# Edge masks made inside the first attention layer, exponentials and weights by groups of five tiles, and a row of numbers held in PSUM

## Chip, cores and metric

One core of a Trainium2 chip runs the whole program. The metric is device time in microseconds of one execution; the times given are of executions on the same chip.

## What is computed

A graph of 3125 nodes with 64 features and 53,125 edges (25,000 random pairs in both directions and a loop at each node) goes through four residual layers, each followed by a layer norm:

```python
x = _layernorm(x + L0(x, src, dst, edge_attr_8))      # relu([x_src, x_dst, attr] W1 + b1) W2 + b2, summed by dst
x = _layernorm(x + L1(src, dst, edge_type_9, x))      # 9 relations both ways, mean over messages
x = _layernorm(x + L2(x, weight, src, dst, edge_type_16))   # 16 relations, summed by dst
x = _layernorm(x + L3(x, src, dst))                   # three attention layers
# one attention layer:
h = x @ W;  e = leaky_relu((h @ a_src)[src] + (h @ a_dst)[dst], 0.2)
ex = exp(e - segment_max(e, dst)[dst])
out = segment_sum(ex / segment_sum(ex, dst)[dst] * h[src], dst) + b
```

L3 adds a second loop at each node, and a pair of nodes can have several edges.

## The kernel before

Nodes are padded to 3200, in 25 blocks of 128 (BLOCKS); five blocks are a chunk (CHUNK).

L0 and L2 work on 110 groups of four edge tiles (GROUPS, GS). In L0, POOL gathers the source rows of a group with four indirect DMAs (`gathers`, L641) into a ring of 20 groups; the slot of a group comes free when DVE has made its messages (L1255), and so from the 21st group on each gather follows that. DVE makes two one-hot matrices of 4 x 128 columns per group by comparing the row of numbers 0 to 127 (`iota_bf`, bfloat16, in SBUF) with the node numbers: `hots` (L1201) for the destinations, used in L2 as well, and `src_hot` (L1239). ACT and DVE split the messages into three bfloat16 parts, PE sums them by destination (L1639), DVE adds the sums (L1232).

L2 does the same with rows of a table in device memory, and beside it counts the edges of each pair of nodes: the edges, sorted by pair of blocks, give one-hot matrices (L1346), PE multiplies them into ten 128 x 128 blocks of counts per group (`sum_pairs`, L1782 zeroes them, L1786 sums), ACT copies nine of them into a window in SBUF (L824) and DVE adds the first (L1364, L1368). A window is written to `pair_counts` in device memory.

Then `pair_counts` holds a dense 3200 x 3200 matrix of edge counts in 25 pieces of five blocks by five blocks (PIECE columns). The mask stage takes all 25 pieces in order: SP loads the piece (`counts_in`), DVE adds the loops on the diagonal (L1405, five pieces, which SP writes back) and compares with zero (L1407), PE turns 25 blocks (L1807) into banks 0 to 3 or 4 to 7 by turns, ACT and DVE scale the result to 0 or -1e30 (L836, L1395), SP writes it to `edge_mask` (`mask_out`).

Each attention layer n has a start and five chunks of destinations. At the start (all five chunks for n = 0, the last for the others): `turn_X` (L1831), `copy_XT_chunk` (L844), `make_h` (L1841), `copy_h_chunk` (L850), `columns` (L1418 to L1422), `turn_as` (L1849), `copy_as_row` (L856). Then `largest` (L1430), a search over all 3200 sources for one block of destinations: mask rows from `edge_mask` plus the row of source scores, its maximum going to `seg_max`. `dst_columns` (L1440), `turn_dst` and `copy_dst_rows` (L862) spread the destination scores of a chunk over the partitions. The chunk loop has 25 tiles, a tile being one block of sources by 640 destinations: `shift` on DVE (L1452), clamp and exponential on ACT (L884, L887), `weigh` with the counts on DVE (L1462), and two sums on PE (L1892, each shown as two matmuls). A ring of six tiles (TRING) holds the weights; `weigh` follows `shift` by four tiles (LAG). Between the tiles stand five `largest` of the next chunk, and from the second chunk on the division of the chunk before (`divide`, L1470 to L1476) and its part of the next layer's start. Each engine runs its instructions in the written order; semaphores are the only waits between them. SP loads the counts three pieces deep and the masks three pieces deep (SLABS), in one queue.

## Time and profile before

| | us |
|---|---|
| median of three runs (2831.59 to 2836.96) | 2831.89 |
| profiled execution | 2831.73 |
| its span, first to last instruction | 2829.7 |
| busy: DVE 77%, PE 60%, ACT 39%, PE weight loads 37%, POOL 35% | |
| mean granted TensorE clock | 0.670 of full |
| DMA: 260 MB, 92 GB/s over the span | |

Busy time is the time in which an engine has an instruction in work; the rest is waiting, and the releaser named beside an idle time is the engine or transfer that ended it. The shares are means over stages that differ, so a stage is read by itself. A matmul of 32-bit operands shows as two instructions. Where several instructions of one kind follow one another, the timeline merges them into one row with a count.

### The profile page before, as it was taken

To read this page: it belongs to the slowest core of one execution; us is meant where nothing else is said; L and a number is where in the kernel's file an instruction comes from. 1 tells how busy PE (TensorE), PEld (TensorE's weight loads), DVE (VectorE), ACT (ScalarE), POOL (GpSimd) and SP (SyncE) were. 2 spreads that over 40 slices of the span, in tenths; PEclk is the share of its full clock that TensorE was granted. 3 is DMA by queue.
4 is the path that set the end of the run, shared out by engine and by line. 5 is a ranking of instruction groups with operands and counts; after the bars stand their busy time and mean duration, and the time that the engine had idled before them with its cause. 6 is when DMAs were issued, how large, how long until landed. Compare 5 with 4: busy or idle time off the path is not lost.

```text
span 2829.7 us, 43471 instructions
## 1 busy us (share of the span) xinstructions
PE 1710.7 (60%) x11105; PEld 1059.3 (37%) x11160; DVE 2185.6 (77%) x5677; ACT 1090.6 (39%) x1850; POOL 983.4 (35%) x952
## 2 busy tenths in 40 slices
PE   2016888877788755445545444367674677736666
PEld 1004666655554334333333344223332333312222
DVE  4876888766565599889899832488887888978988
ACT  2001223322210233333333233266674666836666
POOL 4722777777622077777777000000000000000000
PEclk8555677755565855555565566577786777967888
DMA  4100111111100422222222288333333333333332
GB/s 113 29 8 11 31 32 32 32 30 30 25 1 0 189 73 96 72 91 76 83 84 86 92 300 297 134 116 121 131 114 119 119 116 119 114 137 118 139 106 58
DMA packets 106251, 259.99 MB, mean 92 GB/s; under 512 B 45142, under 2 KB 61207, under 8 KB 103199
## 3 DMA queue, kind: packets, MB, share of 16 engines
q1 hardware_dynamic: 77855, 228.41, 22.7%
q0 software_dynamic: 28160, 28.89, 4.8%
q8 instruction: 92, 1.51, 0.2%
q14 instruction: 144, 1.18, 0.1%
HBM read 179.30 MB, written 77.90 MB: 91 GB/s over the span
## 4 chain that ended last, share of the span: by engine, by line
DVE 40%; PE 28%; issue 12%; POOL 9%; DMA 4%; ACT 3%; DVEq 3%; SPq 1%; POOLq 0%; ACTq 0%
PE PS L1892 9%; DVE arena L1346 8%; DVE arena L1430 8%; DVE arena L1452 6%; POOL rows_ring L641 5%; DVE arena L1462 5%; PE PS L1745 3%; POOL nA L641 3%; DMA arena<-pair_counts 2%; DVE arena L1109 2%; PE PS L1680 2%; PE PS L1677 2%; DVE arena L1110 2%; PE PS L1762 2%; PE PS L1849 1%
## 5 line engine op out<-in xcount | busy, mean ns | idle before, releaser
L1892 PE MATMUL PS<-arena,node_h 128*65 128x320 f32 x1000 | 390.2, 536 | 195.3 <-DVE arena L1462 194.6
L884 ACT ACTIVATE arena<-arena,node_cols 128x640 f32<-128x640 f32 x375 | 309.3, 825 | 259.8 <-DVE arena L1452 259.2
L1346 DVE TENSOR_SCALAR arena<-iota_bf,arena 128x128 bf16<-128x128 bf16 x2200 | 386.1, 289 | 30.0 <-PE PS L1786 28.5
L1452 DVE SCALAR_TENSOR_TENSOR arena<-arena,node_cols 128x640 f32<-128x640 f32 x375 | 329.5, 881 | 95.1 <-PE PS L1892 81.6
L641 POOL DMA_INDIRECT rows_ring<-src_rows,idx_ring x260 | 286.4, 1101 | 177.0 <-DVE nB L1255 98.2
L641 POOL DMA_INDIRECT rows_ring<-rel_rows,idx_ring x260 | 261.5, 1006 | 147.0 <-issue 79.0
L1892 PEld LDWEIGHTS PS<-arena,node_h 128*65 128x65 f32 x1000 | 150.9, 167 | 415.9 <-DVE arena L1462 305.8
L1462 DVE TENSOR_TENSOR arena<-arena 128x640 f32<-128x640 f32 x375 | 306.0, 819 | 0.0
L887 ACT ACTIVATE arena<-arena 128x640 f32<-128x640 f32 x375 | 276.3, 737 | 11.9
L1430 DVE CUSTOM_DVE_ANT_0 arena<-arena 128x3200 bf16<-128x3200 bf16 x75 | 261.4, 3486 | 8.4 <-ACT arena L856 6.6
L1892 PE MATMUL PS<-arena 128*65 128x320 f32 x500 | 197.1, 542 | 94.8 <-DVE arena L1462 94.3
L1782 PE MATMUL PS<-zero_pairs,ident_bf 128*128 128x256 bf16 (+1 forms) x276 | 106.2, 504 | 236.8 <-issue 152.2
L773 ACT ACTIVATE hot_T<-PS 128x512 bf16<-128x512 bf16 x110 | 65.7, 597 | 388.9 <-PE PS L1648 388.9
L1635 PE MATMUL PS<-zero_bf,hot_ring 128*128 128x296 bf16 (+1 forms) x220 | 85.4, 388 | 167.1 <-DVE acc L1232 126.5
L1639 PE MATMUL PS<-xt_area,hot_ring 128*128 128x74 bf16 (+1 forms) x2640 | 180.3, 237 | 0.1
L1639 PEld LDWEIGHTS PS<-xt_area,hot_ring 128*128 128x128 bf16 x2640 | 164.5, 127 | 15.5
L1201 DVE TENSOR_TENSOR hot_ring<-iota_bf,node_loc_bf 128x512 bf16<-128x512 bf16 x220 | 150.3, 683 | 8.5 <-issue 8.5
L1892 PEld LDWEIGHTS PS<-arena 128*65 128x65 f32 x500 | 76.1, 168 | 202.6 <-DVE arena L1462 146.5
L641 POOL DMA_INDIRECT nA<-src_rows,idx_ring x120 | 131.6, 1097 | 36.6 <-issue 36.0
L824 ACT ACTIVATE arena<-PS 128x1152 f32 x110 | 123.1, 1119 | 49.2 <-PE PS L1786 48.7
L1680 PE MATMUL PS<-arena,hot_T 128*128 x1320 | 141.5, 226 | 0.0
L1677 PE MATMUL PS<-arena 24*128 24x64 bf16 x1320 | 137.4, 221 | 0.0
(294 smaller groups left out, 3016.4 us busy)
## 6 DMA issues: line engine op xcount, KB each, us to landing
arena<-pair_counts SPq DMA_DIRECT2D x100, 800.0 KB, 4.4
arena<-edge_mask SPq DMA_DIRECT2D x75, 800.0 KB, 6.0
pair_counts<-arena SPq DMA_DIRECT2D x22, 1600.0 KB
edge_mask<-arena SPq DMA_DIRECT2D x25, 800.0 KB, 5.0
rel_rows<-arena SPq DMA_DIRECT2D x25, 512.0 KB, 2.6
arena<-attr_parts SPq DMA_DIRECT2D x440, 6.0 KB
rows_ring<-src_rows,idx_ring POOLq DMA_INDIRECT x260
rows_ring<-rel_rows,idx_ring POOLq DMA_INDIRECT x260
```

The costliest lines, as they stand in the source:

```text
L641: pool.indirect_dma_start(row_slot(k)[:, s * F:(s + 1) * F], None, table, bass.IndirectOffsetOnAxis(ap=idx_ring[:, c:c + 1], axis=0))\
L884: A.activation(w_slot(t), w_slot(t), ACT.Relu, bias=node_col(n, 3)[:, b:b + 1])\
L887: A.activation(w_slot(t), w_slot(t), ACT.Exp, scale=-1.0).then_inc(S("gexp"), 1)
L1201: return V.tensor_tensor(hot_ring[:, k % HOTS * 512:(k % HOTS + 1) * 512].rearrange("p (s c) -> p s c", s=GS), iota_bf[:, 0:P].unsqueeze(1 ...
L1346: i = V.tensor_scalar(pair_hot(k, a)[:, s * P:(s + 1) * P], iota_bf[:, 0:P], index[:, ds(g * CSTEP + s, 1)], None, ALU.is_equal)
L1430: V.tensor_tensor_reduce(out=masked, in0=slab(mask_slabs, m, NP_), in1=as_rows[n % 2], op0=ALU.add, op1=ALU.max, scale=1.0, scalar=-3e38, ...
L1452: V.scalar_tensor_tensor(out=w_slot(t), in0=rows[:, CHUNK * P:], scalar=node_col(n, 2)[:, b:b + 1], in1=rows[:, 0:CHUNK * P], op0=ALU.min, ...
L1462: V.tensor_tensor(w_slot(t), w_slot(t), slab(count_slabs, m, PIECE)[:, b * CHUNK * P:(b + 1) * CHUNK * P], ALU.mult).then_inc(S("weighted" ...
L1639: i = T.matmul(PS[:, ds(slots[s] * w + b * 512, n_cols)], hot_ring[:, h:h + P], part(kk, a, n_cols)[:, s, :], start=False, stop=s == GS - ...
L1677: T.matmul(ps, attr_ring[0:24, e:e + P], w0_attr_parts[0:24, a * F:(a + 1) * F], start=a == 0, stop=False)
L1680: i = T.matmul(ps, hot_T[:, (kk % 2 * GS + s) * P:(kk % 2 * GS + s + 1) * P], q_parts[:, ds(bs[s] * (3 * F) + a * F, F)], start=False, sto ...
L1892: i = T.matmul(bank(c % 2 * 2 + half, 0, 320, F + 1), node_hs[n % 2][:, b * (F + 2):b * (F + 2) + F + 1], w_slot(t)[:, half * 320:(half + ...
```

## The change

Four parts.

1. *Masks.* The mask stage is gone. Pieces 0 to 4 are made in the start of the first attention layer, one beside each chunk; piece m + 5 is made in the chunk loop beside group m of its first four chunks (a group is five tiles). For a piece: SP loads the raw counts into one of two buffers (`raw_in`), DVE adds the diagonal and compares (`find_present`), PE turns the blocks into banks 4 to 7 (`turn_mask`), ACT and DVE scale (`scale_mask`), DVE searches the scaled piece where it lies (`largest_in_piece`, five searches of 640 columns; the five maxima of a block are reduced in `dst_columns`), and SP writes it out for the second and third layer. In DVE's queue the weighting of a group stands ahead of the scaling and the searches. The first layer loads no masks.
2. *Groups.* The ring holds three groups of five tiles (TRING = 15). Shift and clamp stay by tile; the exponential, the weighting and the wait of PE for weights are one for a group of 3200 columns. The search of layers two and three is one for each group of the first four chunks.
3. *Mask loads* of the second and third layer are issued eight pieces ahead (five before), ahead of the counts of their group.
4. *Row of numbers in PSUM, and the pair windows.* In L0, `hots` and `src_hot` compare a 32-bit copy of the row of numbers that stands in PSUM bank 7. In L2, eleven blocks instead of ten are zeroed, and ACT copies ten instead of nine.

The buffers that only L0 and L2 need and those that only attention needs now lie over one another (`late`).

```diff
-TRING = 6
-LAG = 4
+TRING = 3 * CHUNK
...
+        def w_group(m):
+            return w_ring[:, m % 3 * PIECE:(m % 3 + 1) * PIECE]
+        def raw(m):
+            return raw_counts[:, m % 2 * PIECE:(m % 2 + 1) * PIECE]
+        def staged(m):
+            return mask_stage[:, m % 2 * PIECE:(m % 2 + 1) * PIECE]
# SP
+            def raw_in(m):
+                reached(sp, S("present"), m - 1)
+                if m >= 2 and (m - 2) % (CHUNK + 1) == 0:
+                    sp.wait_ge(S("diagonal_out"), 16 * ((m - 2) // (CHUNK + 1) + 1))
+                sp.dma_start(raw(m), pair_counts[:, m * PIECE:(m + 1) * PIECE])\
+                    .then_inc(S(f"raw_in{m % 2}"), 16)
...
-            for m in range(BLOCKS):
...
-                counts_in(m, m, "present", m - SLABS + 1)
-                if m >= 2:
-                    mask_out(m - 2)
...
+            sp.wait_ge(S("added"), 2 * GROUPS)
+            raw_in(0)
+            for m in range(CHUNK):
+                raw_in(m + 1)
+                diagonal_out(m)
+                mask_out(m)
+            counts_in(0)
+            counts_in(1)
+            for g in range(BLOCKS):
+                m = g + CHUNK
+                if m + 1 < BLOCKS:
+                    raw_in(m + 1)
+                if m < BLOCKS:
+                    diagonal_out(m)
+                counts_in(g + 2)
+                if m < BLOCKS:
+                    mask_out(m)
...
+            for n in range(1, 3):
+                for m in range(SLABS, SLABS + CHUNK):
+                    mask_in(n * BLOCKS + m)
                 for m in range(BLOCKS):
-                    counts_in(BLOCKS * (n + 1) + m, m, "weighted", CHUNK * (BLOCKS * n + m - SLABS + 1))
-                    if m + CHUNK < BLOCKS:
-                        mask_in(n * BLOCKS + m + CHUNK)
+                    after = m + CHUNK + SLABS
+                    if after < BLOCKS or n < 2 and after < BLOCKS + SLABS:
+                        mask_in(n * BLOCKS + after)
+                    if n < 2 or m + 2 < BLOCKS:
+                        counts_in(BLOCKS * n + m + 2)
# ACT
-                    A.activation(window(super_parity(k, 2))[:, ds(at * P + P, (CSTEP - 1) * P)],
-                                 pair_sums(k - 2, 1), ACT.Copy).then_inc(S("pairs_copied"), 1)
+                    A.activation(window(super_parity(k, 2))[:, ds(at * P + P, CSTEP * P)],
+                                 pair_sums(k - 2, 1, CSTEP + 1), ACT.Copy).then_inc(S("pairs_copied"), 1)
...
+                    if n == 0:
+                        scale_mask(c)
...
+                    for q in range(CHUNK):
+                        m = (n * CHUNK + c) * CHUNK + q
+                        for b in range(q * CHUNK, (q + 1) * CHUNK):
+                            t = (n * CHUNK + c) * BLOCKS + b
+                            act.wait_ge(S("gshifted"), t + 1)
+                            A.activation(w_slot(t), w_slot(t), ACT.Relu, bias=node_col(n, 3)[:, b:b + 1])\
+                                .then_inc(S("gclamped"), 1)
+                        if n == 0 and c < CHUNK - 1:
+                            scale_mask(m + CHUNK)
+                        act.wait_ge(S("gclamped"), CHUNK * (m + 1))
+                        A.activation(w_group(m), w_group(m), ACT.Exp, scale=-1.0).then_inc(S("gexp"), 1)
+                        if c < CHUNK - 1 and q == 4:
                             copy_dst_rows(n, c + 1)
+                        if c and q == 1:
                             copy_out_T(n, c - 1)
                         if c and n < 2:
+                            if q == 2:
                                 copy_XT_chunk(n + 1, c - 1)
                                 copy_h_chunk(n + 1, c - 1)
+                            if q == 3:
                                 copy_as_row(n + 1, c - 1)
# DVE
+            link(V.tensor_copy(bank(7, 0, P), lane[:, :]))
+            def numbers(layer):
+                return bank(7, 0, P) if layer == "l0" else iota_bf[:, 0:P]
...
-                    iota_bf[:, 0:P].unsqueeze(1).to_broadcast([P, GS, P]),
+                    numbers(layer).unsqueeze(1).to_broadcast([P, GS, P]),
...
+            def largest_in_piece(m):
+                q = m % CHUNK
+                dve.wait_ge(S("mask_scaled_a"), m + 1)
+                dve.wait_ge(S("mask_scaled_v"), m + 1)
+                dve.wait_ge(S("gas_row"), q + 1)
+                reached(dve, S("masked"), m)
+                for b in range(CHUNK):
+                    w = slice(b * CHUNK * P, (b + 1) * CHUNK * P)
+                    at = BLOCKS + b * CHUNK + q
+                    i = V.tensor_tensor_reduce(out=masked[:, w], in0=staged(m)[:, w],
+                                               in1=as_rows[0][:, q * CHUNK * P:(q + 1) * CHUNK * P],
+                                               op0=ALU.add, op1=ALU.max, scale=1.0, scalar=-3e38,
+                                               accum_out=seg_max[:, at:at + 1])
+                i.then_inc(S("masked"), 1)
...
+                if t % CHUNK == 0:
+                    reached(dve, S("gsummed"), t - TRING + CHUNK)
...
+            def weigh(m):
+                dve.wait_ge(S("gexp"), m + 1)
+                dve.wait_ge(S(f"counts_in{m % SLABS}"), 16 * (m // SLABS + 1))
+                V.tensor_tensor(w_group(m), w_group(m), slab(count_slabs, m, PIECE), ALU.mult)\
+                    .then_inc(S("weighted"), 1)
...
+                if n == 0:
+                    for m in range(CHUNK):
+                        find_present(m)
+                        columns(n, m)
+                        if m:
+                            largest_in_piece(m - 1)
+                        scale_mask(m)
+                    largest_in_piece(CHUNK - 1)
...
+                    for q in range(CHUNK):
+                        m = (n * CHUNK + c) * CHUNK + q
+                        ahead = c < CHUNK - 1
+                        if ahead and n == 0:
+                            find_present(m + CHUNK)
+                        for b in range(CHUNK):
+                            shift(m * CHUNK + b)
+                        if ahead and n:
+                            largest(n, m % BLOCKS + CHUNK)
+                            if q == CHUNK - 1:
                                 dst_columns(n, c + 1)
+                        if m > n * BLOCKS:
+                            weigh(m - 1)
+                        if ahead and n == 0:
+                            scale_mask(m + CHUNK)
+                            largest_in_piece(m + CHUNK)
+                            if q == CHUNK - 1:
+                                dst_columns(n, c + 1)
+                        if c and q == 1:
                             divide(n, c - 1)
+                        if c and q == 2 and n < 2:
                             columns(n + 1, c - 1)
# PE
+            def turn_mask(m):
                 pe.wait_ge(S("present"), m + 1)
+                banks_free()
...
+                    for q in range(CHUNK):
+                        if n == 0 and c < CHUNK - 1:
+                            turn_mask(c * CHUNK + q + CHUNK)
+                        if c < CHUNK - 1 and q == 4:
                             turn_dst(n, c + 1)
+                        if c and q == 1:
                             turn_out(n, c - 1)
                         if c and n < 2:
+                            if q == 2:
                                 turn_X(n + 1, c - 1)
                                 make_h(n + 1, c - 1)
+                            if q == 3:
                                 turn_as(n + 1, c - 1)
+                        if c or q:
+                            sum_group(n, c - (q == 0), (q - 1) % CHUNK)
```

In `sum_group` PE waits once for the weighting of a group and then issues its ten sums.

## Rows read from the trace of the kernel before

**Rows 1.** Stretches: length; busy PE, PEld, DVE, ACT, POOL (count); PEclk; DMA share; GB/s

```profile
253.60:772.20 518.60, 425.05 (x4877) 322.18 (x4874) 381.56 (x1183) 143.87 (x435) 401.09 (x360) 0.62 0.14 30
980.00:1607.00 627.00, 318.85 (x2806) 239.74 (x2860) 570.33 (x2750) 210.70 (x440) 442.31 (x440) 0.58 0.25 81
1622.60:1764.60 142.00, 63.96 (x626) 58.15 (x626) 45.70 (x55) 49.18 (x25) 0.00 (x0) 0.63 0.84 289
1826.60:2146.60 320.00, 220.68 (x665) 101.10 (x665) 274.89 (x367) 206.78 (x275) 0.00 (x0) 0.78 0.31 109
2169.00:2487.90 318.90, 219.47 (x665) 100.50 (x665) 274.76 (x366) 205.51 (x275) 0.00 (x0) 0.79 0.31 108
2510.40:2809.70 299.30, 199.84 (x560) 83.82 (x560) 270.06 (x334) 197.77 (x259) 0.00 (x0) 0.82 0.31 108
```

**Rows 2.** Timeline in L0, POOL and DVE: start, us, instruction, [idle before <-releaser]

```profile
500.03 1.45 POOL L641 DMA_INDIRECT rows_ring<-src_rows,idx_ring  x1 [0.30 <-issue]
...
503.13 0.95 POOL L641 DMA_INDIRECT rows_ring<-src_rows,idx_ring  x1 [0.30 <-issue]
...
499.96 0.68 DVE L1201 TENSOR_TENSOR hot_ring<-iota_bf,node_loc_bf 128x512 bf16<-128x512 bf16 x1
```

**Rows 3.** Groups by line, mask stage: busy us, mean ns, idle before <-releaser

```profile
L836 ACT ACTIVATE arena<-PS,small 128x2048 bf16<-128x2048 bf16 x25 | 49.2, 1967 | 95.4 <-PE PS L1807 90.2 <-DMA edge_mask<-arena 5.2
L1407 DVE TENSOR_SCALAR arena<-arena 128x3200 bf16<-128x3200 uint16 x25 | 24.7, 993 | 80.3 <-DMA arena<-pair_counts 80.1
L1395 DVE TENSOR_SCALAR arena<-PS 128x1152 bf16<-128x1152 bf16 x25 | 18.8, 752 | 4.8 <-PE PS L1807 4.8
```

**Rows 4.** Groups by line, second attention layer

```profile
L1452 DVE SCALAR_TENSOR_TENSOR arena<-arena,node_cols 128x640 f32<-128x640 f32 x125 | 109.9, 881 | 32.2 <-PE PS L1892 27.6 <-ACT arena L862 3.8
L1462 DVE TENSOR_TENSOR arena<-arena 128x640 f32<-128x640 f32 x125 | 102.0, 819 | 0.0
L887 ACT ACTIVATE arena<-arena 128x640 f32<-128x640 f32 x125 | 92.1, 737 | 4.0
L1430 DVE CUSTOM_DVE_ANT_0 arena<-arena 128x3200 bf16<-128x3200 bf16 x20 | 69.7, 3484 | 0.0
```

**Rows 5.** Timeline in L0: first bound gather, 49th message

```profile
258.90 1.44 POOL L641 DMA_INDIRECT rows_ring<-src_rows,idx_ring  x1 [97.63 <-DVE nB L1255]
...
459.71 0.41 DVE L1255 TENSOR_TENSOR nB<-rows_ring,PS 128x256 f32<-128x256 f32 x1
```

**Rows 6.** Groups by line, L0

```profile
L1218 DVE TENSOR_TENSOR xt_area<-nB,xt_area 128x256 bf16<-128x256 f32 x98 | 41.0, 419 | 0.0
L1255 DVE TENSOR_TENSOR nB<-rows_ring,PS 128x256 f32<-128x256 f32 x53 | 22.1, 416 | 34.0 <-DMA rows_ring<-src_rows,idx_ring 34.0
```

**Rows 7.** Timeline, one round of the first layer's start

```profile
1772.64 1.25 PE L1831 MATMUL PS<-ident,X 128*64 128x128 f32 x5 [0.99 <-ACT arena L856]
...
1777.13 0.45 ACT L850 ACTIVATE node_h<-PS 128x330 f32<-128x330 f32 x1 [2.50 <-PE PS L1841]
...
1778.24 1.33 PE L1849 MATMUL PS<-ident,node_cols 128*128 128x128 f32 x5 [1.15 <-DVEq L1423]
...
1780.55 1.25 PE L1831 MATMUL PS<-ident,X 128*64 128x128 f32 x5 [0.99 <-ACT arena L856]
```

**Rows 8.** Timeline, attention layers: single steps and bursts of matmuls

```profile
1828.37 1.28 ACT L887 ACT_TABLE_LOAD   x1
...
1830.81 3.27 DVE L1452 SCALAR_TENSOR_TENSOR arena<-arena,node_cols 128x640 f32<-128x640 f32 x4
...
2130.78 5.60 PE L1892 MATMUL PS<-arena,node_h 128*65 128x320 f32 x20 [0.24 <-DVE arena L1462]
...
2146.57 3.49 DVE L1430 CUSTOM_DVE_ANT_0 arena<-arena 128x3200 bf16<-128x3200 bf16 x1 [2.22 <-ACT arena L856]
...
2232.30 5.14 PE L1892 MATMUL PS<-arena 128*65 128x320 f32 x12 [3.65 <-DVE arena L1462]
...
2244.42 2.39 PE L1892 MATMUL PS<-arena 128*65 128x320 f32 x4 [3.65 <-DVE arena L1462]
```

206 lines of the change are left out of this document (86 added, 120 removed).

## The prediction

> **What bounds the kernel now.** I read the stages first (busy time in stretches cut at their first and last instructions), then the groups by line inside a stage, then the timeline where two engines meet. [rows 1] shows six stretches. In the first, the loop of the edge layer L0, no engine looks full: DVE is busy 382 us of 518.6. POOL's 401 us are 360 gathers, and before each stands an idle 0.30 us that no other engine ends [rows 2], so POOL takes 401.1 + 360 x 0.30 = 509 us: it is the bound. In the second, the relational layer L2, DVE is (570 of 627 us). In the third, making the masks, no engine passes 64 of 142 us, but the DMA share is 0.84 at 289 GB/s and DVE's 25 comparisons wait 80 us for the loaded counts [rows 3]: transfers bound it. In the three attention layers DVE is busy 86 to 90%, and what ends its idle time is PE, late in giving a slot of weights back [rows 4]. The span is 2829.7 us, the profiled execution 2831.73, the median of the runs 2831.89; the sum is made against 2831.7. Terms under 2.5 us without a group are read from the same timelines.
>
> **Row of numbers in PSUM (L0).** POOL's gather takes 0.95 us alone, and 1.45 us where DVE compared two SBUF operands beside it [rows 2]. There are two such comparisons of 0.68 us in each of 110 groups; the change gives both a PSUM operand. L2 has one of them in a group, and there 440 gathers took 442.3 us, 1.005 each, against 401.1 / 360 = 1.114 [rows 1]. I take 1.005 for L0: 360 x (0.30 + 1.005) = 470 us from the first gather that had to wait, at 258.9 [rows 5], so 729 instead of 768: **-39 us**. DVE must keep up: 48 groups, from 253.6 to 459.7, while rows lay ready, took 4.295 us each [rows 5], so it would make the last message at 722, just before POOL is done. Bounds: -50 (DVE's own pace) and 0 (it was not the operand). A loss needs a DVE pace above 5.6 us a group; an addition with a PSUM operand takes 416 ns, a subtraction of two SBUF operands 419 [rows 6], so I exclude it. The Trainium skill (VectorE: DVE Perf Modes, the section on the TRN2 errata) gives 120 fixed cycles for a PSUM source and 58 for an SBUF source; by an estimate from that page two such sources a group make DVE's pace 4.42 and the gain 36 us instead of 39, while the rows show no difference.
>
> **One more column block of pairs (L2).** 128 columns more for ACT's 110 copies, at 0.87 ns a column ((1967 - 737) ns over 1408 columns [rows 3, 4]) 0.11 us each, and as many zero columns for PE. Both lie beside DVE, which is busy 91%: **+1 us**; bounds 0 and +24 (both on the path in all 110 groups).
>
> **Mask stage gone, pieces 0 to 4 made beside the node columns.** Now the layer norm ends at 1622.6 and the first shift stands at 1826.6. All piece transfers but the first layer's 25 mask loads remain, but they go beside that layer, whose DMA share is 0.31 [rows 1]; a group of some 14 us then moves three pieces of 800 KB, 175 GB/s against the 289 reached. What remains on the path is five rounds of turn, copy, make h, copy, turn. A round takes 7.91 us, and the row of scores is turned 0.66 us after the copy of h [rows 7]. In between now come 25 transposes (63.96 / 25 = 2.6 us [rows 1]), ACT's half of the scaling (1.97) and DVE's queue: columns 0.6, five searches of 640 columns (no such row; between 3.48 / 5 = 0.70 and the 0.88 of a shift of as many columns; I take 0.84, so 4.2) and DVE's half, 0.75 [rows 3, 4]. Round 0 has no search: 4.7 instead of 0.66, so 12.0 us; the other four 5.6, so 12.9: 63.6. Then the last search 4.2, a reduction 0.3, columns 0.6, turn 2.4, copy 1.2 and hops 0.4: first shift at 1622.6 + 63.6 + 9.1 = 1695.3, **-131 us** (-143 if the searches hide, -115 at 16 a round). Cover: the raw counts are asked for as soon as the sums are added, some 13 us before the norm ends, and later ones a round ahead.
>
> **Layers 2 and 3 of attention.** Four shifts back to back take 3.27 us, each starting 0.08 before the one ahead ends, so five 4.0 [rows 8]. A weighting of 3200 columns has no row; 5 x 0.82 = 4.1 is the upper bound, and the search shows two inputs of 3200 columns at 3.48, so 3.4 [rows 4]. A group with search costs DVE 4.0 + 3.4 + 3.4 = 10.8 us (now 68 us a chunk, 13.6 a group, waits included). ACT: five clamps at 0.82 or less and one exponential of 737 + 2560 x 0.87 ns = 2.97 us: 7 at most (now 5 x 1.49). PE: 20 matmuls. Twelve that begin at the half clock take 5.14, twenty at full clock 5.60, four at half clock 2.39 [rows 8]; so 5.6, some 7.4 when the burst begins slow, 12 when it stays slow. A slot comes free when its group is summed, one group of DVE later: 10.8 covers 7.4, and the waits on PE go. What is late next is the end of a layer: the last chunk has no search (7.4 a group), DVE waits there for the division (1.8) and the next h (2.8), since both copies stand behind a long exponential; then exponential, weighting and two sums of 5.6 follow one another where now a tile trails by one. Layer 2: chunk 0 7.4 + 4 x 10.8 + 0.6 = 51.2; three chunks of 54 + division 1.6 + columns 0.65 + 0.6 = 56.9; last chunk 37.1 + 2.3 + 4.6 = 44; from the last group's end to the last sum 11.2; from there to the next search 10.2, as now (2136.4 to 2146.6 [rows 8]); 1 us at each of four chunk borders, where the turn of the destination rows stands behind a sum: 51.2 + 170.7 + 44 + 21.4 + 4 = 291 against 318.9: **-28** (-36 without waits, 0 if PE holds a group at 12). Layer 3 has no next layer: 51.2 + 168.6 + 51.7 + 4 = 275.5 against 299.3: **-24** (-30, 0). Eight pieces ahead instead of five costs and gives nothing: no search waits for a load now [rows 4].
>
> **Layer 1 of attention with masks inside.** A group of the first four chunks: comparison 0.92, shifts 4.0, weighting 3.4, scaling 0.7, five searches 4.2: 13.2; twenty of them less the first weighting 260.6. Diagonals 4 x 0.8. Divisions and columns 3 x 2.25. At four borders the destination columns now follow the search, so columns, turn and copy lie open: 4 x 3.5. PE's queue is in order: the sum of a group stands behind the turn of the output, the next h and the next scores, each waiting for an ACT copy behind an exponential, and the next mask is turned behind that sum; the search waits 1 to 2 us in three groups of five: 10. Together 294.6, with last chunk and end 65: 360 against 320: **+40** (+25 without waits and borders, +72 more with PE at the half clock). ACT now scales between exponentials. No row shows whether that loads a table; at 1.28 us a load [rows 8] two a group would bring ACT to 8.9 + 2.6 = 11.5 of 13.2 us, +20 at most. The Trainium skill (ScalarE: Activation LUTs, Table sets) has the cheap functions, identity among them, in every set; by that it is nothing.
>
> Sum: -39 + 1 - 131 + 40 - 28 - 24 = -181: 2831.7 - 181 = **2651 us**.
>
> **Rivals.** *The operand does not free POOL* (0.14): +39, 2690. For: part of a gather's excess may come from the comparisons that stay. Against: the short gather lies where neither of the two runs. *PE is late in layer 1* (0.10): the clock stays at the lower level through its 20 groups; 12 + 2.6 + 1.7 for the other turns (8.6 a chunk) + 2 waiting for ACT = 18.3 instead of 14.7 a group, +72, 2723. For: clock 0.63 under the same transposes [rows 1]. Against: where PE did not rest, twenty matmuls took 5.60 [rows 8]. *Bursts keep PE at the half clock in all three layers* (0.04), the other side: five tiles then take 12 us, with 1.7 for other turns 13.7 in 55 groups and 18.3 in 20, 754 + 366 and ends of 56, instead of my 294.6 + 65 + 291 + 275.5: 1176 against 926, **2901 us**, slower. It decides once a group takes 2.4 us more on the average (181 / 75). For: matmuls after 3.65 us of idling ran at half [rows 8]; now every group ends in such a pause. The Trainium skill (TensorE: Matmul & The Clock Gate, HAM oscillation) describes this: waits between bursts throttle each next burst. Against: 0.78 to 0.82 granted in the layers, with the pauses that the searches make already [rows 1]. *Better than my bounds* (0.05): no waits at all, below 2612.
>
> **Numbers.** Forecast 0.67. Its own range is 2612 (-50, +1, -140, +30, -32, -28: several ends at once) to 2690; I give 2612 to 2715, which leaves out most of the two PE rivals and the better case. 0.2% is what a measurement of this kernel can tell. Faster 0.94, same 0.01, slower 0.05.
>
> **What would show it.** Right: gathers of L0 near 1.0 us and L0's loop some 39 us shorter; the first shift about 73 us behind the norm; groups of 10.8 us in layers 2 and 3 with no wait on PE; layer 1 longer by 40. Wrong: gathers still at 1.1 us; DVE's searches in layer 1 waiting for ACT's scaling or PE's turns for most of a group; a granted clock near 0.5 in the layers.

## The result, and the profile after

The changed kernel took 2639.66 us (median of 4 runs, 2631.70 to 2652.08) beside 2834.43 for the kernel before in the same comparison: a ratio of 0.9317, 95% interval 0.9278 to 0.9355. The forecast was 2651, its range 2612 to 2715. The profiled execution took 2640.02 us, its span is 2638.3. One profiled execution among those below, that of the kernel with sums by tile, was disturbed at the beginning of L2, and only its other stages are compared.

Cut at marks that both traces have (the ends of the layer norms, the first shift, the first search of layers 2 and 3), the spans differ as follows, in us:

| stretch | before | after | difference | forecast |
|---|---|---|---|---|
| to the end of the first norm (start, L0) | 802.9 | 748.7 | -54.2 | -39 |
| L1 | 128.5 | 138.0 | +9.5 | 0 |
| L2 | 691.1 | 698.7 | +7.6 | +1 |
| norm to first shift (masks, start) | 204.0 | 71.5 | -132.5 | -131 |
| attention layer 1 | 320.0 | 356.1 | +36.1 | +40 |
| attention layer 2 | 341.3 | 311.1 | -30.2 | -28 |
| attention layer 3 | 337.2 | 309.6 | -27.6 | -24 |
| sum | 2825.0 | 2633.7 | -191.3 | -181 |

The stretches of the changed kernel that answer to [rows 1], with the same columns; the third is now the whole way from the norm to the first shift. The second, in L2, is cut near its first and last gather; the line above it is the same cut in the kernel before, since the row in [rows 1] is cut wider:

```profile
251.40:721.20 469.80, 404.25 (x4866) 313.42 (x4865) 378.84 (x1182) 141.49 (x435) 347.27 (x360) 0.68 0.17 34
...
983.40:1558.00 574.60, 290.27 (x2537) 217.92 (x2587) 527.71 (x2561) 193.46 (x405) 441.02 (x439) 0.58 0.26 83
...
939.00:1520.00 581.00, 307.65 (x2587) 213.18 (x2587) 527.84 (x2561) 204.32 (x405) 442.63 (x439) 0.60 0.27 82
1585.50:1656.90 71.40, 40.53 (x235) 33.76 (x235) 31.82 (x92) 20.29 (x21) 0.00 (x0) 0.52 0.45 156
1656.90:2013.10 356.20, 230.02 (x1165) 137.35 (x1165) 307.99 (x474) 225.32 (x196) 0.00 (x0) 0.79 0.47 160
2035.50:2324.20 288.70, 199.98 (x665) 101.11 (x665) 264.89 (x267) 188.76 (x174) 0.00 (x0) 0.80 0.40 128
2346.60:2617.00 270.40, 178.02 (x556) 84.63 (x557) 260.94 (x234) 179.59 (x158) 0.00 (x0) 0.82 0.37 122
```

The mask stage, 142 us with a DMA share of 0.84, has no row any more; its transfers show in layer 1, whose DMA share went from 0.31 to 0.47 and its rate from 109 to 160 GB/s. DVE is busy 265 us of the 289 in layer 2 (before 275 of 319): the layer lost 30 us, 10 of them work of DVE and 20 waits. The groups by line of that layer, which answer to [rows 4], and DVE's waits in it (who waited for whom: us in total, times, longest):

```profile
L1524 DVE SCALAR_TENSOR_TENSOR arena<-arena,node_cols 128x640 f32<-128x640 f32 x125 | 101.6, 879 | 5.0 <-ACT arena L909 3.8 <-DVE node_h L1490 0.6 <-DVE nA L1546 0.6
L1532 DVE TENSOR_TENSOR arena<-arena 128x3200 f32<-128x3200 f32 x25 | 87.2, 3487 | 0.4 <-ACT arena L940 0.4
L1498 DVE CUSTOM_DVE_ANT_0 late<-arena 128x3200 bf16<-128x3200 bf16 x21 | 73.2, 3486 | 2.2 <-ACT arena L903 2.2
...
DVE chunk_cols L1540 <- PE PS L1960: 10.1, 2, 8.5
DVE node_cols L1486 <- ACT node_h L897: 8.6, 2, 5.4
DVE arena L1524 <- ACT arena L909: 3.8, 1, 3.8
```

The shift waited 27.6 us for PE before; now it waits for PE not at all. A weighting of 3200 columns takes 3487 ns, against 5 x 819 by tiles. What is left of DVE's waiting stands at two places, in the last chunk and behind it (division, next h) and ahead of the first shift.

### The profile page after: what moved, and what is told of

It is laid out like the page before. It is cut to its first block and busy times, and to the rows that moved or that the text cites. A ratio compares the mean times of both kernels' runs of the same rounds, so it can differ in the third digit from the quotient of the medians.

```text
span 2638.3 us, 43270 instructions
## 1 busy us (share of the span) xinstructions
PE 1633.4 (62%) x11159; PEld 1039.6 (39%) x11160; DVE 2162.9 (82%) x5583; ACT 1044.1 (40%) x1550; POOL 931.0 (35%) x952
## 5 line engine op out<-in xcount | busy, mean ns | idle before, releaser
L687 POOL DMA_INDIRECT late<-src_rows,idx_ring x260 | 256.8, 988 | 175.6 <-DVE nB L1312 98.0
L687 POOL DMA_INDIRECT late<-rel_rows,idx_ring x260 | 263.2, 1012 | 147.3 <-issue 78.6
L1532 DVE TENSOR_TENSOR arena<-arena 128x3200 f32<-128x3200 f32 x75 | 261.4, 3486 | 1.2 <-ACT arena L940 1.2
L1973 PE MATMUL PS<-arena,late 128*65 128x320 f32 x500 | 177.0, 521 | 69.5 <-DVE arena L1532 69.5
L940 ACT ACTIVATE arena<-arena 128x3200 f32<-128x3200 f32 x75 | 215.1, 2868 | 1.8
L1498 DVE CUSTOM_DVE_ANT_0 late<-arena 128x3200 bf16<-128x3200 bf16 x50 | 174.3, 3486 | 5.6 <-ACT arena L903 4.4
L1723 PE MATMUL PS<-xt_area,late 128*128 128x74 bf16 (+1 forms) x2640 | 175.6, 234 | 0.0
L1723 PEld LDWEIGHTS PS<-xt_area,late 128*128 128x128 bf16 x2640 | 162.4, 125 | 15.8
L870 ACT ACTIVATE arena<-PS 128x1280 f32 x110 | 134.8, 1225 | 57.2 <-PE PS L1870 56.9
L1764 PE MATMUL PS<-arena,late 128*128 x1320 | 139.7, 222 | 0.0
```

What stands on the lines that cost most here:

```text
L687: pool.indirect_dma_start(row_slot(k)[:, s * F:(s + 1) * F], None, table, bass.IndirectOffsetOnAxis(ap=idx_ring[:, c:c + 1], axis=0))\
L870: A.activation(window(super_parity(k, 2))[:, ds(at * P + P, CSTEP * P)], pair_sums(k - 2, 1, CSTEP + 1), ACT.Copy).then_inc(S("pairs_copie ...
L940: A.activation(w_group(m), w_group(m), ACT.Exp, scale=-1.0).then_inc(S("gexp"), 1)
L1498: V.tensor_tensor_reduce(out=masked, in0=slab(mask_slabs, m, NP_), in1=as_rows[n % 2], op0=ALU.add, op1=ALU.max, scale=1.0, scalar=-3e38, ...
L1532: V.tensor_tensor(w_group(m), w_group(m), slab(count_slabs, m, PIECE), ALU.mult)\
L1723: i = T.matmul(PS[:, ds(slots[s] * w + b * 512, n_cols)], hot_ring[:, h:h + P], part(kk, a, n_cols)[:, s, :], start=False, stop=s == GS - ...
```

## Experiments

### The row of numbers: taken out, and done alone

In the changed kernel:

```diff
-                return bank(7, 0, P) if layer == "l0" else iota_bf[:, 0:P]
+                return iota_bf[:, 0:P]
```

> The changed kernel with both comparisons of L0 reading the row of numbers from SBUF again. Theory (the operand set POOL's pace): gathers in L0 back from 0.965 to about 1.11 us, first to last message back from 470 to about 519 us, the whole 2640 + 51 = about 2690. Rival (something else in the new layout shortened the gathers): gathers stay at 0.965, the whole stays at 2640. The relational layer L1, which no edit touches, was 128.5 us before and 138.0 after the change, with a granted clock of 0.57 and 0.52: if that hangs on the moment at which PE's pauses fall, this kernel may show another value again; if it hangs on the edits, 138.

And the kernel before with nothing but this part of the change (the copy into bank 7 and `numbers` in both comparisons of L0):

> The kernel before with only the row of numbers in PSUM for L0. Theory: message to message 470 us instead of 518.6, the whole 2832 - 50 = about 2782, and no other stage changes. Rival (the gain needs the new layout of the buffers too): under 10 us. L1 as in the kernel before (128.5) if its length hangs on the layout; 128 to 138 if it hangs on the moment.

Measured: 2684.26 us without the row (4 runs, ratio to the kernel before 0.9487, 0.9454 to 0.9519), 2789.43 with the row alone (0.9846, 0.9813 to 0.9879). So the row is worth 1.5 to 1.7%, 41 to 45 us by the medians, with or without the rest of the change. In the traces L0 is 47 and 50 us shorter with it, and L1, which the row does not touch, 9 us longer both times (128.5 without, 138.0 and 137.4 with it). The gathers of L0 by line on POOL, first in the kernel before, then in the changed one and in the changed one without the row:

```profile
L641 POOL DMA_INDIRECT rows_ring<-src_rows,idx_ring x216 | 237.5, 1100 | 163.2 <-DVE nB L1255 98.2 <-issue 62.2 <-ACT idx_ring L713 2.7
```

```profile
L687 POOL DMA_INDIRECT late<-src_rows,idx_ring x216 | 207.8, 962 | 162.0 <-DVE nB L1312 98.0 <-issue 61.6 <-ACT idx_ring L759 2.4
```

```profile
L687 POOL DMA_INDIRECT late<-src_rows,idx_ring x216 | 236.0, 1092 | 162.6 <-DVE nB L1312 97.7 <-issue 63.1 <-ACT idx_ring L759 1.8
```

A gather is 0.96 us where the comparisons have one SBUF operand and 1.09 to 1.10 where they have two; the idle time ahead of it does not change. All 360 that follow a message: 1.114 us before, 0.965 after. The Trainium skill (GPSIMD Engine Reference, section Specifications) has GpSimd share its SBUF interfaces with VectorE and contend with VectorE's instructions of two SBUF inputs; these three rows agree.

The row is now 32 bits wide as well as in PSUM, and no run changes one without the other. The timeline speaks for the place. In the changed kernel a gather beside a subtraction whose operands both lie in SBUF, one of them 32 bits wide (L1275), is still longer, and one beside a comparison with the row in PSUM (L1258) is not:

```profile
323.34 0.68 DVE L1258 TENSOR_TENSOR late<-PS,node_loc_bf 128x512 bf16<-128x512 f32 x1
...
323.66 0.94 POOL L687 DMA_INDIRECT nA<-src_rows,idx_ring  x1 [0.30 <-issue]
...
326.06 0.42 DVE L1275 TENSOR_TENSOR xt_area<-nB,xt_area 128x256 bf16<-128x256 f32 x1
...
326.15 1.15 POOL L687 DMA_INDIRECT nA<-src_rows,idx_ring  x1 [0.30 <-issue]
```

Counted over the 360 gathers, with an overlap of 0.05 us or more: the 122 that overlap a comparison and neither L1275 nor L1267, which has two such operands as well, take 0.94 us each, 0.95 at most; the 127 that overlap one of these two and no comparison take 0.98 on the average and up to 1.19.

L0 now ends at another limit. POOL alone would need 360 x (0.30 + 0.965) = 455 us from its first bound gather at 256.7 on, to 712, and its last gather ends at 713.4; the last message stands at 721.2, and the last twenty messages are 3.9 us apart. DVE's groups by line in L0 of the changed kernel:

```profile
L1258 DVE TENSOR_TENSOR late<-PS,node_loc_bf 128x512 bf16<-128x512 f32 x107 | 73.0, 682 | 7.9 <-issue 7.9
...
L1267 DVE SCALAR_TENSOR_TENSOR nB<-nB,xt_area 128x256 f32<-128x256 f32 x109 | 46.4, 425 | 73.2 <-ACT xt_area L792 72.8
```

DVE is busy 379 of 470 us and waits 73 for ACT's first parts: the chain of DVE, ACT and PE sets the pace, 4.29 us a group. The comparison with the PSUM operand takes 682 ns, as the one with two SBUF operands did (0.68 us, [rows 2]). By the estimate that the prediction made from the Trainium skill (VectorE: DVE Perf Modes, the TRN2 errata) the pace would have gone from 4.295 to 4.42 us; the 682 ns do not agree with it. The pace itself can't tell: the first 49 messages came 4.288 us apart, but 4.363 in the kernel without the row and 4.21 to 4.43 in the others with it.

### All 25 masks ahead of layer 1

The turns, scalings and searches of pieces 5 to 24 are issued behind those of pieces 0 to 4, and leave the chunk loop (the maxima of all chunks then get places of their own):

```diff
+                    for m in range(CHUNK, BLOCKS):
+                        find_present(m)
+                        largest_in_piece(m - 1)
+                        scale_mask(m)
...
-                        if ahead and n == 0:
-                            find_present(m + CHUNK)
```

> The changed kernel with pieces 5 to 24 made, searched and written in one run ahead of the first chunk of layer 1, and none inside its groups. Theory A (a piece costs DVE 5.4 us wherever it stands, and inside the groups its transfers and PE's and ACT's part are hidden): outside, a piece takes 6 to 8 us, since raw counts in and mask out are 1.6 MB, 5.7 us at the 289 GB/s of the old mask stage; 20 of them 120 to 160, groups of layer 1 fall from 13 to 7.4 plus waits, some 105 us less; the whole 15 to 55 us slower than the changed kernel, 2655 to 2695. Rival B (the gain of the mask part comes from searching the piece where it lies, not from the place): within 10 us of the changed kernel. Rival C (pieces inside disturb PE's queue so much that outside is better): faster than 2630.

Measured: 2667.4 us (4 runs, ratio 0.942, 0.9391 to 0.945), 28 more than the changed kernel. From the norm to the first shift 203.5 us (+132.0, 6.6 a piece), layer 1 251.9 (-104.2). So twenty pieces cost 6.6 us each outside the layer and 5.2 inside, and the order alone, pieces beside the groups of layer 1, is worth the 28 us. Against the kernel before, this kernel has the same start (203.5 to 204.0, with the searches of all chunks now in it) and a layer 1 that is 68 us shorter. The 28 and the 68 are the 96 us that masks and layer 1 gave together; which part of the 68 is the searches that left the layer and which the longer groups, no run separates.

### Ten blocks of pairs instead of eleven

```diff
-                for a in range(0, CSTEP + 1, 4):
+                for a in range(0, CSTEP, 4):
```

and ACT's copy nine blocks wide, as before.

> The changed kernel with nine blocks copied and ten zeroed in L2, as before the change. Theory (the eleventh block delays DVE through PE): L2, from the norm of L1 to the norm of L2, falls from 698.7 back to about 691 us. Rival (L2's 7.6 us come from elsewhere, such as the moment of the clock): it stays near 698. The whole 2632 or 2640, which one look can't tell apart; the stage can.

Measured: 2625.37 us in one run; L2 690.7 us, 8.0 less than in the changed kernel. By itself this says that the eleventh block costs 8 us. Two later kernels speak against it: with eleven blocks and nothing but a delay ahead of or behind L0, L2 took 690.1 and 686.9. DVE is busy 600 us of L2 in the kernel with the delay ahead of L0 and 601 in another of the same chip with eleven blocks, whose L2 took 699.9. What differs is its waiting, most of it ahead of the addition of a window's first block (L1426 and L1425), 17.0 and 25.1 us:

```profile
DVE arena L1426 <- issue: 8.9, 8, 4.1
DVE arena L1426 <- ACT arena L870: 8.1, 3, 3.0
```

```profile
DVE arena L1425 <- issue: 25.1, 11, 4.9
```

With ten blocks this wait is 22 to 23 us. One wait of DVE goes with the block in every trace: its one-hot matrices wait 28.5 to 28.8 us for PE's sums of pairs in the three kernels with ten blocks and 30.6 to 33.0 in the eleven with eleven, some 2 to 4 us more. In the traces L2 takes 690 to 691 us in the three kernels with ten blocks, 695 to 700 in eight with eleven, and 687 and 690 in these two. What decides the rest stays open; the block costs between nothing and 8 us.

### Two groups in the ring instead of three

```diff
-TRING = 3 * CHUNK
+TRING = 2 * CHUNK
```

and the weights of group m go to place m % 2.

> The changed kernel with a ring of two groups (ten tiles, still more than the six of the kernel before). Theory (working by groups needs the third group, because a slot comes free only when a whole group is summed): each shift waits for the sum of the group two ahead, 5.6 to 7.4 us, so groups of layers 2 and 3 go from 10.8 to 17 or 18 and the last chunk's from 7.4 to 13 or 15; the three layers together some 450 us longer, about 3090, slower than the kernel before. Rival (the ring is deep enough in any case, the gain is fewer instructions): under 30 us more.

Measured: 3089.0 us, one run; the layers take 453.2, 488.0 and 491.8 us. A stretch of layer 2 of this kernel, DVE's waits:

```profile
DVE arena L1524 <- PE PS L1973: 121.9, 16, 8.8
```

With two groups the first shift of a group waits for the sums of the group two before it, 8.8 us at the longest, and the groups of layers 2 and 3 last 18 to 20 us. This is the wait on PE that groups of five tiles bring, and the third group in the ring keeps it out.

### In layer 1, weighting behind the search

```diff
-                        if m > n * BLOCKS:
-                            weigh(m - 1)
                         if ahead and n == 0:
                             scale_mask(m + CHUNK)
                             largest_in_piece(m + CHUNK)
                             if q == CHUNK - 1:
                                 dst_columns(n, c + 1)
+                        if m > n * BLOCKS:
+                            weigh(m - 1)
```

> The changed kernel with the weighting of a group behind the scaling, the searches and the border's columns of layer 1 (the order that the change's title names, undone). Theory (weighting ahead covers the wait for PE's turn and ACT's scaling): DVE reaches the scaling 3.4 us sooner, while PE still sums, and the sums start later: groups of 13 become about 17 or 18, layer 1 from 356 to 420 or 450, less the borders, which are then hidden (4 x 3.5). Rival (DVE is never held up there): layer 1 shorter by the 14 us of the borders, 342.

Measured: 2716.49 us, one run; layer 1 432.1 (+76), layers 2 and 3 as in the changed kernel. DVE's waits in layer 1:

```profile
DVE arena L1462 <- PE PS L1900: 70.8, 18, 5.2
DVE late L1475 <- ACT arena L884: 26.5, 20, 2.1
```

L1900 is the turn of the mask, L1462 DVE's half of the scaling. PE's queue is in order, so the turn of a piece stands behind the sum of the group before, and that sum waits for a weighting which DVE now makes after the search of the piece before. In layer 1 of the changed kernel DVE waits 4.7 us for ACT's scaling and never for the turn.

### Exponentials by tile

```diff
-                        if n == 0 and c < CHUNK - 1:
-                            scale_mask(m + CHUNK)
-                        act.wait_ge(S("gclamped"), CHUNK * (m + 1))
-                        A.activation(w_group(m), w_group(m), ACT.Exp, scale=-1.0).then_inc(S("gexp"), 1)
+                            if n == 0 and c < CHUNK - 1 and b % CHUNK == CHUNK - 1:
+                                scale_mask(m + CHUNK)
+                            act.wait_ge(S("gclamped"), t + 1)
+                            i = A.activation(w_slot(t), w_slot(t), ACT.Exp, scale=-1.0)
+                        i.then_inc(S("gexp"), 1)
```

> The changed kernel with the exponential by tile again; weighting and sums stay by group. Theory (DVE bounds, ACT has time): groups of 10.8 stay 10.8 and layers 2 and 3 are the same or, at the ends and at the copies behind the exponential, 3 to 6 us shorter each, since the last exponential ends 2 us sooner. Rival (ACT's saved 1.2 us a group is what shortened the groups): the last chunk's groups go from 7.4 to 7.6 or more and the layers grow by 5 to 15 us each.

Measured: 2680.19 us, one run; layer 1 382.9 (+26.8), layer 2 315.6 (+4.5), layer 3 310.3 (+0.7). I had expected layers 2 and 3 to become shorter or stay, and that was wrong. DVE's longest wait in layer 1 of this kernel, and the same wait in the changed kernel:

```profile
DVE late L1475 <- ACT arena L884: 4.7, 6, 2.1
```

```profile
DVE late L1476 <- ACT arena L884: 33.6, 20, 6.1
```

ACT's half of the mask's scaling (L884) now comes after five clamps and four exponentials that alternate, 0.83 and 0.74 us each, and the search of the piece waits for it in each of the 20 groups. In the changed kernel it comes after the five clamps and ahead of the one exponential of 2.87 us. In layers 2 and 3, which make no masks, the form of the exponentials was worth 4.5 and 0.7 us. In layer 1 the form of the exponentials and the place of the scaling changed together; the 20 waits are waits for the scaling.

### Masks loaded five pieces ahead, as before

```diff
-                for m in range(SLABS, SLABS + CHUNK):
+                for m in range(SLABS, CHUNK):
...
-                    after = m + CHUNK + SLABS
+                    after = m + CHUNK
```

> The changed kernel with masks asked for five pieces ahead, as before the change. Theory (no search waits for a load either way): layers 2 and 3 within 2 us of 311 and 293 us (first search to last sum). Rival (the loads ahead of the counts are what keeps groups at 10.8): searches wait for their mask, some us in each of the first groups, 10 us or more a layer.

Measured: 2733.27 us, one run; layer 2 355.5 (+44), layer 3 357.8 (+48). DVE's longest wait in layer 2 of this kernel, and a piece of its timeline in order of time (SPq is the queue of transfers):

```profile
DVE late L1498 <- DMA arena<-edge_mask: 40.8, 18, 3.6
...
2146.50 3.49 DVE L1532 TENSOR_TENSOR arena<-arena 128x3200 f32<-128x3200 f32 x1
2149.90 4.06 DVE L1524 SCALAR_TENSOR_TENSOR arena<-arena,node_cols 128x640 f32<-128x640 f32 x5
2150.01 0.33 SPq L574 DMA_DIRECT2D arena<-pair_counts  x1
2150.39 0.43 SPq L581 DMA_DIRECT2D arena<-edge_mask  x1
2156.59 3.49 DVE L1498 CUSTOM_DVE_ANT_0 late<-arena 128x3200 bf16<-128x3200 bf16 x1 [2.63 <-DMA arena<-edge_mask]
```

The load of counts (L574) waits for the end of a weighting, which sets its buffer free, and the load of a mask (L581) stands behind it in the same queue. At five pieces ahead that mask is the one the next search reads. It is asked for at 2150.39; the five shifts last until 2154; the mask is there at 2156.59. The changed kernel asks for the mask of a piece three groups earlier:

```profile
2050.32 3.49 DVE L1532 TENSOR_TENSOR arena<-arena 128x3200 f32<-128x3200 f32 x1
2050.43 0.32 SPq L581 DMA_DIRECT2D arena<-edge_mask  x1
2053.72 4.06 DVE L1524 SCALAR_TENSOR_TENSOR arena<-arena,node_cols 128x640 f32<-128x640 f32 x5
2053.83 0.33 SPq L574 DMA_DIRECT2D arena<-pair_counts  x1
```

Here the mask's load goes as soon as a search has ended, and ahead of the counts.

### ACT's copies ahead of the exponential

`copy_out_T`, `copy_XT_chunk`, `copy_h_chunk` and `copy_as_row` are moved from behind the exponential of their group to just before it:

```diff
+                        if c and q == 1:
+                            copy_out_T(n, c - 1)
...
                         act.wait_ge(S("gclamped"), CHUNK * (m + 1))
                         A.activation(w_group(m), w_group(m), ACT.Exp, scale=-1.0).then_inc(S("gexp"), 1)
```

> The changed kernel with ACT's copies of out_T, of XT and h and of the row of scores placed ahead of the group's exponential instead of behind it. Theory: in the changed kernel the groups in which they stand are the long ones (12.4 and 11.5 us in layer 2 against 10.8, 15.4 and 14.8 in layer 1 against 12.9, 10.7 and 11.4 in the last chunk against 7.4), because DVE's division and PE's next turn wait for a copy that stands behind an exponential of 2.87 us. With the copy ahead, layer 1 gets 5 to 9 us shorter, layer 2 4 to 7, layer 3 1 to 4, and the whole 8 to 18 us, some 2627 us beside 2640. Rival 1: PE's turn comes late anyway, behind the sum of a group, so that ACT then waits for PE with the exponential behind it: same or up to 10 us longer. Rival 2: the long groups come from the searches' loads and not from the copies: within 2 us.

Measured: 2633.16 us (5 runs), ratio 0.9307, 0.9292 to 0.9322: not apart from the changed kernel's 0.9317. In the traces the layers are shorter by 3.6, 6.2 and 1.7 us, 11.5 together, but L0 of the profiled execution was 8 us longer (477.5 against 469.8; see the last section). Nearly all of the gain stands in the last chunk of a layer: its groups of 10.7 and 12.1 us in layer 1 became 10.4 and 8.1, in layer 2 10.7 and 11.4 became 9.0 and 8.1. The groups of 12.4 and 11.5 us in the middle of layer 2 did not move, so there my theory was wrong: 10.8 + 1.6 and 10.8 + 0.7 are the division and the columns themselves, work of DVE and no wait.

### Beside that, the sums of the last two groups by tile

```diff
+                if m % BLOCKS >= BLOCKS - 2:
+                    for b in range(CHUNK):
...
+                        V.tensor_tensor(w_group(m)[:, w], w_group(m)[:, w], slab(count_slabs, m, PIECE)[:, w],
+                                        ALU.mult).then_inc(S("tile_weighted" if b < CHUNK - 1 else "weighted"), 1)
```

> The kernel with the copies ahead of the exponential, and beside that the weighting and the sums of the last two groups of each layer tile by tile (the sum of a tile waits for its own weighting alone). Theory: at the end of a layer exponential, weighting of 3.5 us and two sums of 5.6 us now follow one another; by tiles a sum trails its weighting by one tile, which takes 4 to 6 us off the end of each of the three layers: 12 to 18 us less than the kernel with the copies alone, some 2612 us. Rival: PE comes to the sums after a rest and is at its lower clock, 0.24 us a matmul more, so that the sums last as long as before and the end is 1 to 2 us a layer shorter.

Measured: 2614.97 us, ratio 0.9246, 0.923 to 0.9262; five executions between 2610.72 and 2619.38. This is the fastest kernel here, and 18 us below the one with the copies alone, but not for the reason I gave: the layers are 2.1, 1.0 and 2.3 us shorter, 5.4 together, and L0 is 13 us shorter (464.6 against 477.5). PE's last sums of layer 2 in the changed kernel and in this one:

```profile
2294.80 5.60 PE L1973 MATMUL PS<-arena,late 128*65 128x320 f32 x20 [1.40 <-DVE arena L1532]
...
2302.18 10.98 PE L1973 MATMUL PS<-arena,late 128*65 128x320 f32 x40 [1.78 <-DVE arena L1532]
```

```profile
2315.78 16.36 PE L1985 MATMUL PS<-arena,late 128*65 128x320 f32 x60 [0.35 <-DVE arena L1538]
```

PE has no time to give: three groups of sums, 16.4 us, follow one another without a gap, and in the changed kernel only gaps of 1.4 and 1.8 us stood ahead of the first two of them. PE's sums, not the weighting ahead of them, end a layer. That is the outcome of the rival, 1 to 2 us a layer, but not for its reason: twenty matmuls took 5.45 us here, less than the 5.60 of [rows 8], so PE was not slow.

### A delay of 20 us behind L0, and one ahead of it

Behind L0 (PE rests), and ahead of L0:

```diff
+            for _ in range(11):
+                link(V.tensor_tensor(nB[:, :], nA[:, :], nA[:, :], ALU.mult))
             layer_norm(0)
```

```diff
-            link(V.tensor_copy(bank(7, 0, P), lane[:, :]))
+            for _ in range(62):
+                link(V.tensor_copy(bank(7, 0, P), lane[:, :]))
```

> The changed kernel with 20 us of idle work on DVE (eleven squares into a scratch area) between the loop of L0 and the layer norm ahead of L1, in which PE rests. Open: L1, whose code the change does not touch, took 128.5 us in the kernel before and 138.0 in the changed one, because PE keeps the full clock for the first 20 us of it in the one and for the first 10 in the other. Theory A, the rest ahead of it decides (PE's work in L0 ended slower and sparser in the kernel before): L1 takes 128 to 130 us here, and the kernel with the same delay ahead of L0 stays at 137 to 139. Theory B, only the moment at which L1 begins decides: both kernels, which shift it by the same 20 us, change alike. Theory C, the pace of PE in L0 decides: neither changes, 136 to 139 in both.

> The changed kernel with 20 us of idle work on DVE ahead of the loop of L0 (the row of numbers is copied 62 times instead of once), so that L0 and all behind it begin up to 20 us later while PE works in L0 and rests behind it as in the changed kernel. Theory A (the rest ahead of L1): L1 stays at 137 to 139 us. Theory B (the moment): L1 changes as it does in the kernel with the delay behind L0. Theory C (the pace of L0): 136 to 139 in both. The run is 15 to 20 us longer than the changed kernel.

Measured, one run each: 2647.56 and 2650.89 us; L1 takes 135.8 and 137.8. The kernels with the row of numbers and no delay have 135.2 to 135.8 (four) and 137.4 to 138.1 (six), so neither delay brought the 128.5 back: theories A and B are out as the cause of 7 to 10 us. Three stretches each, with the columns of [rows 1]: 130 us ahead of the rise of the granted clock in L1, the time at full clock, the rest of L1. First the kernel before, then the one without the row:

```profile
676.20:806.20 130.00, 92.84 (x867) 69.87 (x866) 79.23 (x209) 31.98 (x85) 78.41 (x69) 0.51 0.10 21
806.20:823.20 17.00, 16.43 (x65) 9.06 (x64) 11.02 (x9) 3.04 (x7) 6.86 (x5) 1.00 0.00 1
823.20:931.50 108.30, 89.84 (x173) 44.26 (x172) 64.67 (x57) 5.28 (x12) 28.18 (x21) 0.50 0.00 0
```

```profile
668.60:798.60 130.00, 93.95 (x878) 70.61 (x878) 79.27 (x209) 31.85 (x85) 78.17 (x69) 0.51 0.12 21
798.60:815.70 17.10, 16.53 (x65) 9.07 (x64) 11.10 (x10) 3.04 (x7) 7.00 (x5) 1.00 0.00 1
...
```

Then the changed kernel and the one that rests 20 us ahead of the norm:

```profile
622.80:752.80 130.00, 102.28 (x1196) 80.49 (x1194) 101.48 (x281) 40.13 (x114) 74.54 (x73) 0.72 0.13 24
752.80:759.60 6.80, 6.19 (x25) 3.69 (x26) 2.64 (x3) 1.40 (x4) 1.39 (x1) 0.98 0.01 2
759.60:886.70 127.10, 108.64 (x209) 53.58 (x208) 72.84 (x65) 6.37 (x15) 33.64 (x24) 0.50 0.00 0
```

```profile
640.30:770.30 130.00, 89.20 (x1008) 70.24 (x1006) 107.50 (x249) 33.30 (x95) 62.36 (x60) 0.65 0.10 20
770.30:780.60 10.30, 9.39 (x40) 5.07 (x39) 3.77 (x3) 3.04 (x7) 2.79 (x2) 0.98 0.00 0
...
```

PE has one stretch at the full clock at the beginning of L1 and works at half clock to its end, and the length of that stretch is the length of L1: 17 us of it in the two kernels with 128.5, 10.2 or 10.3 in the five with 135.2 to 135.8, 6.8 or 6.9 in the seven with 137.4 to 138.1. What parts the two groups is the row of numbers: the two kernels without it are the two with 128.5, and taking it out and doing it alone showed this in both directions. The granted clock over the 130 us ahead of the rise parts them too: 0.51 in those two, 0.61 to 0.74 in the twelve with the row, whose L0 is faster. So theory C alone is left standing. But among the twelve the clock ahead does not order the stretch: 6.8 us follow on 0.61 in the kernel with masks five pieces ahead, 10.2 on 0.74 in the one with ten blocks of pairs. That the row lengthens L1 is shown; that it does so by way of the clock in L0 is not, as no run set that clock by itself.

## Why the forecast held, and where it missed

The sum missed by 10 us of 191, and it is partly luck that it came so near, as errors of both signs stand in it: L0 and the layers 2 and 3 gave 21 us more than forecast, masks and layer 1 another 5, and L1 and L2 took 16 back.

- **Row of numbers.** The mechanism was right, and e1 and e2 show it in both directions. The mis-sized term is the gather: 0.965 us, not the 1.005 of L2. With it POOL is done at 713, and the pace of the messages becomes the bound: the last message stands at 721.2, where the forecast put DVE's own pace (722) as its lower bound, -50. Of the 54.2 us in the table 48.8 are the loop, 2.2 stand ahead of it and 3.3 behind.
- **Pair block.** +7.6 instead of +1, inside the bounds of 0 and 24. Some 2 to 4 us of it are a wait that goes with the block in every trace; the rest is not settled, as told above.
- **L1** was not in the sum: +9.5 us in code that the change does not touch. The step that failed is the assumption that what is not edited keeps its time; the row of numbers lengthens it, and its length followed PE's full-clock stretch, which was 6.8 us instead of 17.
- **Start.** The first shift stands 71.5 us behind the norm, forecast 73. Searches of 640 columns follow one another at 0.75 us instead of the 0.84 taken.
- **Layer 1.** +36.1, forecast +40. Twenty groups, borders among them, sum to 288.9 us, forecast 294.6. The shortest take 12.9 (forecast 13.2, the searches being shorter), a border 16.7 - 12.9 = 3.8 (forecast 3.5). The 10 us that the forecast gave to searches waiting for PE's turn are 4.7 us of waiting for ACT's scaling and none for PE; DVE waits another 3.8 in these groups for ACT's copy of the next h. No table load is added: in the ACT queue from the start of the masks to the last norm there is one at L940 and one at the norm, 1283 ns each, as before. The rival of a PE that is late in layer 1 did not come: the granted clock is 0.79, and DVE never waits for a turn.
- **Layers 2 and 3.** Groups of 10.8 us and a last chunk of 44.3 us in layer 2 (forecast 10.8 and 44). The 4 us at chunk borders, from the turn of the destination rows behind a sum, did not come: a border is 11.5 - 10.8 = 0.7, the columns' own work. That is the 2 to 4 us by which both layers beat the forecast. The end of a layer is PE's, as forecast (11.2 for the last two groups; the sums take 10.98).
- **Eight pieces ahead costs and gives nothing: this step failed.** It gives 44 + 48 = 92 us, half of the whole gain, in the sense that the new groups can't do without it. I read from [rows 4] that no search waited for a load, and left out that weighting by groups moves the wait for which the queue of transfers stands still. For PE's queue in layer 1 I had asked what stands behind a wait; for SP's queue I had not.
- **The bursts at half clock** (the rival on the other side). The layers had 0.79, 0.80 and 0.82 granted, as before (0.78, 0.79, 0.82). What came is the case between: of the 25 bursts of twenty matmuls in layer 2, seven took 5.5 to 5.6 us and eighteen 6.9 to 8.6, none the 12 of the rival, and a group of 10.8 covers them. Bursts of the changed kernel in layer 2:

```profile
2053.86 8.56 PE L1973 MATMUL PS<-arena,late 128*65 128x320 f32 x20 [19.64 <-DVE arena L1532]
2064.65 5.60 PE L1973 MATMUL PS<-arena,late 128*65 128x320 f32 x20 [2.23 <-DVE arena L1532]
2075.44 8.02 PE L1973 MATMUL PS<-arena,late 128*65 128x320 f32 x20 [5.19 <-DVE arena L1532]
...
2177.87 8.00 PE L1973 MATMUL PS<-arena,late 128*65 128x320 f32 x20 [0.48 <-DVE arena L1532]
```

The Trainium skill (TensorE: Matmul & The Clock Gate, HAM oscillation) describes bursts that are each throttled after a wait. Here the seven bursts behind the longest waits, 3.11 to 19.64 us, took 7.1 to 8.6 us, which agrees; those behind shorter waits took anything from 5.5 to 8.6, so the wait just ahead of a burst does not tell by itself.

## What to carry to other kernels

When a step is made coarser, follow the one wait that each transfer queue stands on: a load that was early enough by tiles was late by 2.3 us on the average in 18 of a layer's 20 searches, and asking three pieces earlier was worth 92 us over two layers. An in-order queue pays for order more than for length: weighting ahead of the scaling was worth 76 us, the scaling ahead of the exponentials some 27. A ring must be deep in whole steps: the third group was worth some 450. A comparison's operand was worth over 40 us by way of another engine, so look at what a bound engine's instructions last beside which neighbour.

## What the runs showed of the hardware

In the twelve kernels with the row of numbers in PSUM the length of L0 goes with the clock that TensorE was granted in it. The changed kernel had 469.80 us at 0.68 (the first row of the result). Stretches of L0 in the kernels with exponentials by tile, with copies ahead, and with sums by tile (columns as in [rows 1]):

```profile
253.50:729.90 476.40, 413.59 (x4866) 319.87 (x4865) 379.39 (x1183) 141.56 (x435) 346.39 (x360) 0.65 0.18 33
```

```profile
254.00:731.50 477.50, 416.24 (x4866) 321.50 (x4864) 378.88 (x1182) 141.51 (x435) 348.09 (x360) 0.64 0.17 33
```

```profile
252.80:717.40 464.60, 396.92 (x4878) 309.06 (x4875) 377.78 (x1183) 141.49 (x435) 347.26 (x360) 0.71 0.17 34
```

DVE and POOL do the same work in the same time; PE's busy time and the length move together, and the other eight kernels with the row lie between, 466 to 474 us at 0.66 to 0.69. None of these edits touches L0, so by the profiled executions 13 of the 18 us between the last two kernels come with a clock that the L0 of the one got and that of the other did not, if their other executions had the same; why it differs between kernels is open. In differences of two kernels here, some 10 us are of this kind, and only the stage that an edit touches tells what the edit did.
